# Setup with the tokens loaded ahead of the rest, the condition's gates by three small matmuls, one transfer per expert, and the two value halves next to each other

### What does this kernel compute?

```
def moe(x, cond, ...):                       # x [32, 64, 256], cond [32, 1, 64]
    var = mean(x * x, axis=-1)
    xn = rms_w * (x * rsqrt(var + 1e-6))
    gate = xn @ wg_W + wg_b + (cond @ gg_W + gg_b)          # 8 experts
    topk_w, topk_i = top_k(softmax(gate), 2)
    h1 = relu(x @ W1[e] + b1[e])             # 256 -> 512, for the two chosen experts
    h2 = relu(h1 @ W2[e] + b2[e])            # 512 -> 512
    return sum_over_chosen(topk_w * (h2 @ W3[e] + b3[e]))   # 512 -> 256

def attn(s, ...):                            # 16 heads of 64, causal, sequences of 64
    q, k, v = (tanh(s @ W + b) for W, b in ((Wq, bq), (Wk, bk), (Wv, bv)))
    return tanh(softmax(q @ k.T / 8, causal) @ v @ Wo + bo)

x = x + attn(moe(x, cond, ...), ...)
x = x + ffn4bit(attn2(x, cond, ...), ...)    # attn2: 16 heads of 16
```

### Which lines change?

The synchronisation engine waits for both halves of `x_t` before it issues anything else. The small tables follow, each expert is one transfer from a host array in which each partition's 16 KB lie together, the bias table `b3` is issued after the first three experts have landed, experts 3 to 7 also wait for the first two gathers, and two tables that are needed late move to the end. The condition's part of the gates is now computed per sequence (32 x 8), spread by VectorE to 32 x 256 with the identity, and brought to the tokens by two matmuls in between the token matmuls; four transposes and a copy are no longer there. VectorE reads the expert number of a tile ahead of the waits; ScalarE copies the second tile's tokens before the first tile's activations. In the attention, the two matmul groups of the values stand next to each other.

```diff
@@ -239,8 +239,9 @@
         sq_t = r(KH, TOK)
         gate_w = r(KH, GATE_PAD)
         ones_w = r(GATE_PAD)
-        gg_w = r(GATE_PAD, parts=AUG_K)
-        gate_t, cond_t = r(4 * P), r(4 * P)
+        gate_t = r(4 * P)
+        ones_b = r(SEQ, parts=BATCH)
+        cond_of = r(TT * 2 * EXP, parts=BATCH).rearrange("p (i h e) -> p i h e", h=2, e=EXP)
         var, rstd, newton = (r(TT) for _ in range(3))
...
@@ -488,31 +490,30 @@
             sp.dma_start(cols[:, :], t_in["cols"]).then_inc(cols_loaded, 16)
             for k in range(KH):
                 sp.dma_start(x_t[:, k, :], t_in["x_t"][k * P:(k + 1) * P, :]).then_inc(xt_loaded[k], 16)
+            for k in range(KH):
+                sp.wait_ge(xt_loaded[k], 16)
             sp.dma_start(rows[:, :], t_in["rows"].to_broadcast([P, row_n])).then_inc(small_loaded, 16)
+            sp.dma_start(we2, t_in["we2_t"].rearrange("(k p) n -> p k n", p=P)).then_inc(small_loaded, 16)
+            sp.dma_start(w_delta, t_in["ffn_dw"].rearrange("(k p) n -> p k n", p=P)).then_inc(small_loaded, 16)
+            sp.dma_start(setup_rows, t_in["setup_rows"].to_broadcast([P, set_n])).then_inc(small_loaded, 16)
+
+
+            for e in range(EXP):
+                if e == SETUP_FROM:
+
+                    sp.wait_ge(moe_loaded, 16 * e)
+                    sp.dma_start(b3[:, :], t_in["b3"].to_broadcast([P, EXP * HID])).then_inc(b3_loaded, 16)
+                    sp.wait_ge(arena_free, 1)
+                    for n in range(2):
+                        sp.wait_ge(x_gathered[n], 16)
+                elif e:
+                    sp.wait_ge(moe_loaded, 16 * e)
+                sp.dma_start(arena[:, e * E_SIZE:(e + 1) * E_SIZE], t_in["experts"][e]).then_inc(moe_loaded, 16)
+                if e == SETUP_FROM + 1:
+                    sp.dma_start(w_raw, t_in["ffn_w"].rearrange("(k p) n -> p k n", p=P)).then_inc(ffn_loaded, 16)
             for half in range(2):
                 sp.dma_start(half_rows[half * SEQ:(half + 1) * SEQ, :],
-                             t_in["half_rows"][half:half + 1, :].to_broadcast([SEQ, half_n])).then_inc(small_loaded, 16)
-            sp.dma_start(setup_rows, t_in["setup_rows"].to_broadcast([P, set_n])).then_inc(small_loaded, 16)
-            sp.dma_start(we2, t_in["we2_t"].rearrange("(k p) n -> p k n", p=P)).then_inc(small_loaded, 16)
-            sp.dma_start(w_raw, t_in["ffn_w"].rearrange("(k p) n -> p k n", p=P)).then_inc(ffn_loaded, 16)
-            sp.dma_start(w_delta, t_in["ffn_dw"].rearrange("(k p) n -> p k n", p=P)).then_inc(ffn_loaded, 16)
-
-
-            def expert(e):
-                at = e * E_SIZE
-                for name, off, k, n in (("w1", W1_AT, KH, MID), ("w2", W2_AT, KM, MID), ("w3", W3_AT, KM, HID)):
-                    sp.dma_start(arena[:, at + off:at + off + k * n].rearrange("p (k n) -> p k n", n=n),
-                                 t_in[name][e].rearrange("(k p) n -> p k n", p=P)).then_inc(moe_loaded, 16)
-
-            for e in range(EXP):
-                if e == 0:
-                    expert(e)
-                    sp.dma_start(b3[:, :], t_in["b3"].to_broadcast([P, EXP * HID])).then_inc(b3_loaded, 16)
-                    continue
-                sp.wait_ge(moe_loaded, 48 * e)
-                if e == SETUP_FROM:
-                    sp.wait_ge(arena_free, 1)
-                expert(e)
+                             t_in["half_rows"][half:half + 1, :].to_broadcast([SEQ, half_n])).then_inc(half_loaded, 16)
             sp.wait_ge(setup_done, 1)
             sp.wait_ge(fa_stored, 16)
             sp.wait_ge(y_ps, LAST_MIXED + 1)
...
@@ -564,10 +565,6 @@
                                    pattern=[[-1, SEQ]], channel_multiplier=1).then_inc(mask_set, 1)
             pool.wait_ge(mask_set, 2)
-            pool.memset(gg_w, 0.0).then_inc(gg_set, 1)
-            pool.wait_ge(gg_set, 1)
-            pool.wait_ge(aug_loaded, 16)
-            pool.tensor_copy(gg_w[:, 0:EXP], part("gg", AUG_K)).then_inc(gg_set, 1)
             pool.iota(row_slot, pattern=[[P, MIXED]], base=FULL * P, channel_multiplier=1,
                       allow_small_or_imprecise_dtypes=True).then_inc(row_slot_set, 1)
             pool.wait_ge(ids_set, 1)
...
@@ -627,29 +624,31 @@
             pe.wait_ge(consts_set, 1)
             keep_busy(24)
-            pe.wait_ge(gg_set, 2)
-            for g in range(4):
-                last = mm(ps[g * GATE_PAD:(g + 1) * GATE_PAD, 1, :], gg_w,
-                          part("cond", AUG_K)[:, g * 8:(g + 1) * 8].unsqueeze(2).to_broadcast([AUG_K, 8, SEQ]),
-                          start=True, stop=True, tile_position=(0, g * GATE_PAD))
-            last.then_inc(cond_ps, 1)
+            pe.wait_ge(aug_loaded, 16)
+            mm(ps[0:BATCH, 1, 0:EXP], part("cond", AUG_K), part("gg", AUG_K), start=True, stop=True).then_inc(cond_ps, 1)
             pe.wait_ge(gatew_set, 2)
             for k in range(KH):
                 pe.wait_ge(xt_loaded[k], 16)
                 for g in range(4):
                     mm(ps[g * GATE_PAD:(g + 1) * GATE_PAD, 0, :], gate_w[:, k, :], x_t[:, k, g * 512:(g + 1) * 512],
                        start=k == 0, stop=False, tile_position=(0, g * GATE_PAD))
+                if k == 0:
+                    pe.wait_ge(cond_set, 2)
+                    by_half = cond_of.rearrange("p i h e -> p h i e")
+                    for h in range(2):
+                        last = mm(ps[h * SEQ:(h + 1) * SEQ, 3, 0:TT * EXP], ones_b, by_half[:, h], start=True, stop=True,
+                                  tile_position=(0, h * SEQ))
+                    last.then_inc(cond_ps, 1)
                 pe.wait_ge(squared, k + 1)
                 pe.wait_ge(squared_rest, k + 1)
                 for g in range(4):
                     last = mm(ps[g * GATE_PAD:(g + 1) * GATE_PAD, 0, :], ones_w, sq_t[:, k, g * 512:(g + 1) * 512],
                               start=False, stop=k == KH - 1, tile_position=(0, g * GATE_PAD))
             last.then_inc(gate_ps, 1)
-            pe.wait_ge(gatet_set, 2)
+            pe.wait_ge(gatet_set, 1)
             pe.wait_ge(consts_set, 8)
-            for b, src in ((2, gate_t), (3, cond_t)):
-                for n in range(4):
-                    last = pe.transpose(ps[:, b, n * P:(n + 1) * P], src[:, n * P:(n + 1) * P], ident[:, :])
+            for n in range(4):
+                last = pe.transpose(ps[:, 2, n * P:(n + 1) * P], gate_t[:, n * P:(n + 1) * P], ident[:, :])
             last.then_inc(gatetok_ps, 1)
...
@@ -1102,8 +1101,8 @@
                 l2_ffn(t - 3)
                 tail_busy(t, TT + 1, 26)
                 l1_v(t, 0)
+                l1_v(t, 1)
                 l2_turn_p(t - 2, 0)
-                l1_v(t, 1)
                 l2_turn_p(t - 2, 1)
                 l1_out(t - 1)
                 l2_context(t - 2)
...
@@ -1200,9 +1198,11 @@
                     if exists(j + 1, SLOT_TILES):
                         relu1(j + 1)
                 else:
+                    if j == -1:
+                        copy_x(1)
                     if exists(j + 1, SLOT_TILES) and not mixed(j + 1):
                         relu1(j + 1)
-                    if exists(j + 2, SLOT_TILES):
+                    if exists(j + 2, SLOT_TILES) and j != -1:
                         copy_x(j + 2)
                     if mixed(j + 1):
                         relu1(j + 1)
@@ -1429,8 +1429,10 @@
             step(dve.tensor_copy(ids_h, iota_id.rearrange("p c i -> p (c i)")))
             step(dve.memset(scan_zero, 0.0))
             step(dve.memset(seg[:, 0:1], 0.0))
+            dve.memset(ones_b, 1.0).then_inc(cond_set, 1)
             dve.wait_ge(cond_ps, 1)
-            dve.tensor_copy(cond_t, bank(1)).then_inc(gatet_set, 1)
+            tt(cond_of, ident[0:BATCH, 0:BATCH].rearrange("p (i h) -> p i h", h=2).unsqueeze(3).to_broadcast([BATCH, TT, 2, EXP]),
+               ps[0:BATCH, 1, 0:EXP].unsqueeze(1).unsqueeze(1).to_broadcast([BATCH, TT, 2, EXP]), ALU.mult).then_inc(cond_set, 1)
             for k in range(KH):
                 dve.wait_ge(xt_loaded[k], 16)
                 tt(sq_t[:, k, TOK // 2:TOK], x_t[:, k, TOK // 2:TOK], x_t[:, k, TOK // 2:TOK], ALU.mult).then_inc(squared_rest, 1)
...
@@ -1450,7 +1452,8 @@
             step(tt(rstd, rstd, newton, ALU.mult))
             quad_e = logit.rearrange("p (g n) e -> p g n e", n=4)
             step(tt(quad_e, by_tile(2)[:, :, :, 0:EXP], quad(rstd).unsqueeze(3).to_broadcast([P, 4, 4, EXP]), ALU.mult))
-            step(tt(quad_e, quad_e, by_tile(3)[:, :, :, 0:EXP], ALU.add))
+            dve.wait_ge(cond_ps, 2)
+            step(tt(logit, logit, bank(3, TT * EXP).rearrange("p (i e) -> p i e", e=EXP), ALU.add))
             for c in range(TOPK):
                 src = logit if c == 0 else masked
...
@@ -1551,27 +1554,31 @@
                 return dve.value_load(row_expert[g * UNIT:g * UNIT + 1, nth(j):nth(j) + 1], min_val=0, max_val=EXP - 1)
             def take_w1(j):
+                if j == EXP:
```

(40 more changed lines are left out.)

### Where does the old version spend its time?

One profiled execution on the slowest core, in us unless ns is written; L12 is line 12 of the kernel. 1 busy time (PEld: TensorE's weight loads), 2 busy tenths in 40 slices (PEclk: granted clock), 3 DMA queues, 4 the chain that ended last, 5 costly groups with the idle time before them and its releaser, 6 DMA issues.

```text
span 775.8 us, 22474 instructions
## 1 busy us (share of the span) xinstructions
PE 738.0 (95%) x9282; PEld 625.6 (81%) x9282; DVE 497.4 (64%) x1099; ACT 281.0 (36%) x823; POOL 84.8 (11%) x95
## 2 busy tenths in 40 slices
PE   6289999999999999999999999999999999999886
PEld 3189999569999999778977887797788779778775
DVE  3846665745444444247777877877787788678756
ACT  3032212241221221345633643563465346435420
POOL 2121112511111101110000000000000000000000
PEclk9599999999999999999999999999999999999899
DMA  9787311316110103210000000001000000000000
GB/s 317 272 270 265 131 33 44 102 42 245 41 42 29 42 22 114 78 33 5 23 29 22 10 29 29 15 16 30 22 15 23 29 22 10 29 16 9 8 9 15
DMA packets 29586, 49.27 MB, mean 64 GB/s; under 512 B 3307, under 2 KB 19051, under 8 KB 28973
## 3 DMA queue, kind: packets, MB, share of 16 engines
q1 hardware_dynamic: 20432, 32.47, 12.2%
q0 software_dynamic: 3744, 10.49, 4.5%
q10 hardware_dynamic: 5309, 4.87, 1.9%
HBM read 41.00 MB, written 6.82 MB: 62 GB/s over the span
## 4 chain that ended last, share of the span: by engine, by line
PE 87%; DMA 6%; DVE 4%; SPq 1%; issue 1%; ACT 1%; DVEq 0%; POOL 0%; POOLq 0%
PE ps L743 15%; PE ps L844 15%; PE ps L777 7%; PE ps L929 7%; PE ps L713 7%; PE ps L870 7%; DMA arena<-in_w 5%; PE ps L895 4%; PE ps L949 3%; PE ps L920 2%; PE ps L888 2%; PE ps L980 2%; PE ps L961 2%; PE ps L1027 2%; PE ps L995 2%; PE ps L1044 2%
## 5 line engine op out<-in xcount | busy, mean ns | idle before, releaser
L844 PE MATMUL ps<-arena,l_weights 128*128 128x128 f32 x1024 | 125.8, 276 | 0.0
L743 PE MATMUL ps<-h_t,w_now 128*128 128x128 f32 x1056 | 123.5, 275 | 1.0 <-DVE h_t L1611 1.0
L743 PEld LDWEIGHTS ps<-h_t,w_now 128*128 128x128 f32 x1056 | 120.5, 192 | 1.3 <-issue 1.2
L844 PEld LDWEIGHTS ps<-arena,l_weights 128*128 128x128 f32 x1024 | 119.3, 192 | 1.1
L1169 ACT ACTIVATE h_t<-ps,cols 128x128 f32<-128x128 f32 x132 | 37.7, 368 | 167.9 <-issue 149.4
L1586 DVE COPY w_now<-arena 128x2048 f32 x33 | 40.5, 1227 | 81.2 <-PE ps L743 70.8
L1240 ACT ACTIVATE arena<-ps,cols 128x128 f32<-128x128 f32 x256 | 73.1, 371 | 19.4 <-PE ps L844 19.4
L610 POOL DMA_INDIRECT arena<-expert_out,slot_of x32 | 30.6, 956 | 357.6 <-DVE arena L1637 308.9
L713 PEld LDWEIGHTS ps<-xg_t,w_now 128*128 128x128 f32 x528 | 63.4, 192 | 5.2 <-ACT xg_t L1152 2.6
L713 PE MATMUL ps<-xg_t,w_now 128*128 128x128 f32 x528 | 65.1, 276 | 2.0 <-DVE w_now L1572 1.5
L579 POOL DMA_INDIRECT xg<-in_x,slot_tok x36 | 41.3, 1147 | 193.4 <-PE ps L692 161.7
(11 more groups left out here) (301 smaller groups left out, 1110.0 us busy)
## 6 DMA issues: line engine op xcount, KB each, us to landing
arena<-in_w SPq DMA_DIRECT2D x16, 512.0 KB, 7.2
arena<-in_w SPq DMA_DIRECT2D x8, 1024.0 KB, 6.6
expert_out<-y ACTq DMA_DIRECT2D x36, 128.0 KB, 1.7
arena<-in_x_t SPq DMA_DIRECT2D x2, 1024.0 KB, 6.0
arena<-in_x SPq DMA_DIRECT2D x16, 128.0 KB, 2.3
out<-arena SPq DMA_DIRECT2D x16, 128.0 KB, 1.7
b<-in_b SPq DMA_DIRECT2D x1, 1024.0 KB, 13.1
l_weights<-in_wq SPq DMA_DIRECT2D x1, 1024.0 KB, 4.9
```

Of the source, the lines that this page charges most:

```text
L743: last = mm(ps[:, 2, m * P:(m + 1) * P], w2_now[:, k, m * P:(m + 1) * P], h1_t[j % 2][:, k, :], start=k == 0, stop=k == KM - 1)
L844: last = mm(ps[:, b, c * P:(c + 1) * P], wt[:, k, f:f + P], m_t[:, k, :], start=k == 0, stop=k == KH - 1)
```

### How long did it take before?

| what | us |
|---|---|
| median of 3 runs | 776.12 |
| the profiled execution's own time | 777.57 |
| its span in the trace | 775.8 |
| TensorE's matmuls busy, whole span | 738.0 (95%) |
| of these in 0 to 55.79 us | 32.25 of 55.79 |
| of these in 55.79 to 330 us | 273.05 of 274.21 |
| of these in 330 to 430 us | 98.97 of 100.00 |
| of these in 430 to 730 us | 298.87 of 300.00 |
| of these in 730 to 776 us | 34.85 of 46.00 |
| DMA engines busy in 0 to 55.79 us | 83% |

### What did the forecast say?

It took a serial line to bound the setup and TensorE's own work everything after 55.79 us. Savings of 1.5 (setup), 1.8 (first expert tiles) and 2.4 us (attention) led from 776.1 to 770.4 us, range 767.5 to 773.7.

### What happened to the run time?

The edit saved 0.6% of the run time.

The changed kernel takes 772.5 us (median of all 6 runs) where the kernel before takes 776.16 us (median of 6 runs); the ratio is 0.994 with a 95% interval of 0.9926 to 0.9954, so 3.6 to 5.7 us less. One of the six executions took 1488.76 us with TensorE's matmuls at half speed from end to end (a value matmul 1142 ns instead of 599 ns), and is left out of the ratio; the profile shown here is of a later execution of the same kernel, of 771.41 us.

A forecast was written before the change was run, and what follows sets the result against it.

The forecast's parts named there:

- Attention: Attention rounds: value halves side by side save one change of shape, 0.1 to 0.25 us for each of 15 tiles, 2.4 us.
- Setup: Serial line from tokens landing to first expert tiles: earlier gates and four fewer transposes save 1.5 us together.
- the gate matmuls would start with the tokens: Setup: a tiny product replaces the condition's wide expansion, so gate matmuls could start at 6.25 us instead of 7.42 us.
- the dropped transposes bring about 0.3 us: Setup: four of eight transposes fall away; of their 0.55 us some 0.3 us count, as the square root awaits its table.
- the gates are done about 1.2 us sooner: Setup: with gate matmuls starting when the tokens land, the gates finish about 1.2 us sooner.
- 0.3 us for the two new small matmuls: Setup: two small matmuls come in behind the gate matmuls and take some 0.3 us.
- loading the tokens alone adds little: Setup loads: issuing the tokens alone gains little, since they already stand first in their queue.
- First expert tiles: Second expert tile: about 0.9 us saved before its layer 1 and 0.9 us before its layer 2, together 1.8 us.
- bring the second layer 1 forward by 0.9 us: Second tile's layer 1: hoisted expert read and earlier token copy take about 0.9 us off its 1.49 us weight-copy wait.
- The sum: Whole kernel: 1.5 us setup, 1.8 us expert tiles and 2.4 us attention add to 5.7 us, from 776.1 to 770.4 us.
- The slower case: Expert tiles: gathers or weights come 6 us late, tiles wait and it ends at 779 us; chance of slower 0.04.

### Why was the prediction right in its total and wrong in its parts?

**The main cause.** The kernel became faster because the two value matmul groups of an attention round, which fill 64 columns of TensorE's array each, no longer have four transposes of full 128 columns between them. That order alone, with nothing else changed but VectorE's order to suit it, took 771.67 us against 775.84 us (ratio 0.9949, 0.9933 to 0.9966), and the whole change has 0.994. One turn from the value shape to the transposes and back costs 0.30 us: the stretch of 16 value matmuls and 8 transposes takes 4.52 us with one turn, 4.82 us with two (before) and 5.42 us with four, and with four the kernel took 784.26 us against 776.42 us. In 14 rounds both groups are there, and 14 x 0.30 = 4.2 us. The traces place it there: from the second expert tile's layer 2 to the end of the span it is 720.0 us before, 720.0 us with only the early reads and the swapped token copy, 719.7 us with only the condition's gates changed, but 715.9 us with only the attention order and 716.1 us with the whole change.

**Attention: right mechanism, size too small.** The prediction gave 0.1 to 0.25 us per round and 2.4 us in all, for 15 rounds; the runs show 0.30 us in each of 14. It looked at the start after the transposes, 0.59 us; but the last value matmuls ahead of them are slow to end too, and there no weights are loaded for the transposes until 0.81 us after the last load. The two value groups go from 1.87 us and 1.86 us to 3.59 us together, and the transposes from 0.59 and 0.50 us to 0.93 us: 0.14 and 0.16 us. Both ends of a turn cost, about 0.15 us each. It is not the transposes as such: in the kernel before, four of them between matmuls of full width take 0.43 us from their start to the next (490.18 to 490.61 us), 0.16 us less than ahead of value matmuls. The Trainium skill says in TensorEngine Tiling (Array Packing), under Key Properties, that changing the tiling mode, not just the tile, drains the engine. The traces agree with it, and 0.15 us is what such a change costs here.

**Setup: 1.5 us forecast, 0.5 to 1.0 us in the traces, none that the runs can tell.** That the gate matmuls would start with the tokens was right (6.43 us instead of 7.42 us), and so was that the dropped transposes bring about 0.3 us: the gates' transposes started 0.68 us sooner, the ranking matmuls 0.96 us. The failed step is "the gates are done about 1.2 us sooner": they were done 0.70 us sooner (13.48 against 14.18 us). The start gains 7.42 - 6.25 = 1.17 us by the prediction's own rows, and its 0.3 us for the two new small matmuls had still to come off; these took 0.6 us at the lower pace of that execution and 0.36 us at full pace. In executions at full pace the line is not TensorE's there, since the gates wait for VectorE's squares, and the first tile comes 0.53 us sooner. With the small matmuls alone the kernel took 776.28 us against 775.84 us, a ratio of 1.0005 (0.9992 to 1.0017). That loading the tokens alone adds little was right: they landed at 6.3 us either way. The other changes to the loads (one transfer for each expert, the new order of the tables) were not tried alone; all that the whole change has beside the attention order comes to nothing that the runs can tell, 771.43 against 771.67 us.

**First expert tiles: 1.8 us forecast, -0.07 us in the trace.** The step that failed is that reading the expert number early and copying the second tile's tokens ahead would bring the second layer 1 forward by 0.9 us. The prediction took its wait for one on the weight copy alone. But in the kernel before ScalarE's copy of the tokens ended at 46.57 us and the weight copy at 46.58 us, so an earlier weight copy by itself could give next to nothing. Nor could the order of ScalarE's work: that layer 1 also writes the PSUM bank which ScalarE's activations of the first tile still read, and the swapped copy put those activations back from 42.75 to 43.78 us (the first figure is from the whole change with the copy in its old place). The wait grew from 1.49 to 2.18 us. The early read did help the second layer 2, by 0.62 us where 0.9 us was forecast (from the first layer 2 to the second 6.99 us before, 6.37 us after), so the two nearly cancel: 12.83 us became 12.90 us. With the copy back in its old place, the rest of the change kept, the stretch took 12.13 us, and the second layer 1 came only 0.12 us sooner after the first than before the change. With only the reads and the swap the kernel took 776.73 us against 775.84 us, a ratio of 1.0016 (1.0004 to 1.0027).

**The sum** of 5.7 us came out at 3.6 to 5.7 us, and that it came so near is luck: the attention gain was taken too small, 2.4 us for about 4, and 3.3 us for the setup and the tiles, of which no more than about 0.5 to 1 us is in any trace, made up for it.

**The slower case** did not come about: the first tile did not wait for its gather but started straight behind the filler matmuls, VectorE waited 2.9 us in all for experts without holding TensorE up, and TensorE was never idle between 53.47 and 100 us.

### What carries over to other kernels?

When TensorE is the limit, count how often its order turns between matmuls on a part of the array and full ones, and put groups of one shape together where the waits allow it; here every turn there and back cost 0.30 us without one idle microsecond on the page, so it shows only as the distance between starts. Before an engine's work is reordered to start something sooner, list every wait of what is to start, the free PSUM bank among them, with the time at which each ends: here two ended 0.01 us apart, and the profile names only the last. And add up a forecast's terms only with each one checked alone: a right total can be one large term and two that are not there.

### What did the runs show of the hardware?

TensorE's pace in the setup differs between executions of the same instructions. The kernel before's first expansion matmuls took 1.94 us at 5.71 us (the later groups of the same size stayed near it until that at 13.13 us, which took 1.05 us); with only the attention order changed, the same group at 5.70 us took 1.06 us:

```profile
5.70 1.06 PE L632 MATMUL ps<-arena 66*32 66x512 f32 x8 [1.52 <-POOL arena L570]
```

The transposes started at 14.88 us in the one and at 12.35 us in the other, 2.5 us apart, which is more than the 1.5 us that were forecast for the setup. The runs of the kernel before range from 774.49 to 778.1 us; that this pace is the reason is not shown, as the kernel before has a single trace. The 64 filler matmuls ahead of the first tile differ likewise: 5.48 us in the kernel before, 4.02 us in the kernel with only the attention order changed. The Trainium skill says in TensorE: Matmul & The Clock Gate, under What's actually happening, that the number of matmuls before the clock rises varies from run to run of one kernel; these traces agree.

The granted clock in the rows does not show this first rise. In 0 to 2 us and 2 to 4 us of the changed kernel (columns: window, its length, busy us and count by engine, granted clock, DMA share, GB/s) it reads 1.00, while the 24 matmuls of 128 columns from 1.43 us on took 2.74 us, 114 ns each, as slow as where the row reads the lower of the two levels, 1.2 GHz:

```profile
2.00:4.00 2.00, 2.00 (x21) 1.90 (x18) 0.11 (x1) 0.76 (x1) 1.99 (x3) 1.00 0.97 340
```

In 36.7 to 39.5 us of the kernel before, where the row reads 0.50, 28 such matmuls took 2.80 us, 100 ns each:

```profile
36.70:39.50 2.80, 2.80 (x28) 2.76 (x28) 1.21 (x4) 0.00 (x0) 1.96 (x2) 0.50 0.98 348
```

The execution of 1488.76 us shows it at full length: its granted clock reads 1.00 over the whole span, while a value matmul took 1142 ns in it and 599 ns in the execution of 771.41 us. The pace of the matmuls, not the row, tells the level in such a stretch.
